# Reordering the tail's products, and unread products in the first batch's empty places

## What was changed

The order of the last products is changed: the up products of tiles 0 and 1 are ahead of the logits of half 0, both down products are ahead of the count's product ("routed"). ScalarE's exponential of the gap then follows both its up tiles, and VectorE's `route` is ahead of its read of ("down", 1). In the first batch TensorE does four 128x128 products of the identity, which nothing reads, at each side step that `runs` leaves out.

```diff
-             ("up", 3), ("logits", 1), ("down", 2), ("down", 3), ("t2", 0), ("t2", 1), ("logits", 0), ("up", 0), ("up", 1),
-             ("down", 0), ("routed", 0), ("down", 1)]
+             ("up", 3), ("logits", 1), ("down", 2), ("down", 3), ("t2", 0), ("t2", 1), ("up", 0), ("up", 1), ("logits", 0),
+             ("down", 0), ("down", 1), ("routed", 0)]
...
-            ("down", 2), ("down", 3), ("logits", 0), ("down", 0), ("routed", 0), ("down", 1)]
+            ("down", 2), ("down", 3), ("logits", 0), ("down", 0), ("down", 1), ("routed", 0)]
...
             for tile in END_COPIED:
                 n, (what, t) = END_TILES.index(tile), tile
-                if tile == ("up", 1):
-                    exp_gap(B - 1)
                 act.wait_ge(end_full, n + 1)
...
                     nc.scalar.activation(h, h, ACT.Square).then_inc(hidden_ready, 1)
+            exp_gap(B - 1)
...
                 kind, t = SIDE[unit_of(b, g)][s - 1 if second else s]
+                if first and kind not in ("end", "turn") and not runs(kind, g, first, last):
+                    for k0, b0, n0 in before:
+                        pe.wait_ge(taken[k0], (at1 if k0 in ("ffn", "gen") else at)(b0, TILES[k0], n0 + 1))
+                    keep_busy(4)
+                    return before
                 if kind == "turn" or not runs(kind, g, first, last):
                     return before
...
-                if tile == ("down", 0):
+                if tile == ("down", 1):
                     route(b)
```

## The computation

```python
num = exp(einsum(q_rot, k_rot) * scale)                # rotated q and k
den = sum(exp(einsum(q, k) * scale), axis=-1)          # plain q and k, no mask
attn = where(causal, num / den, 0)
x = x + (attn @ v) @ Wout + bout
xf = layernorm(x)
out_shared = square(relu(xf @ Ws1)) @ Ws2
logits = xf @ Wr
rw = softmax(top_k(logits, 2))
prob = trunc(einsum(rw, one_hot(top_idx)))             # 1 only where a weight is 1
out_routed = sum_e prob[e] * (square(relu(xf @ W1[e])) @ W2[e])
x = x + out_shared + out_routed
```

## The kernel as it stood

| | |
|---|---|
| median of 3 runs (lowest, highest) | 1653.8 us (1652.38, 1654.6) |
| profiled execution, time | 1653.4 us |
| profiled execution, span | 1651.7 us |
| TensorE busy | 1502.0 us (91%) |
| ScalarE busy | 1592.1 us (96%) |
| VectorE busy | 845.9 us (51%) |
| GpSimd busy | 531.2 us (32%) |
| mean granted clock of TensorE | 0.989 |
| chain of waits, by engine | ScalarE 87%, TensorE 7%, issue 3%, VectorE 1% |

### One profiled run, no edit

The page is one execution under the profiler, slowest core; times in us unless marked ns, Lnnn a source line. Parts: engine busy times, 40 slices in busy tenths (PEclk is TensorE's granted clock), DMA queues, the critical chain, the costliest instruction groups (busy, mean ns, idle before and its releaser), DMA issues.

```text
span 1651.7 us, 25986 instructions
## 1 busy us (share of the span) xinstructions
PE 1502.0 (91%) x8442; PEld 598.3 (36%) x8442; DVE 845.9 (51%) x1949; ACT 1592.1 (96%) x2651; POOL 531.2 (32%) x919
## 2 busy tenths in 40 slices
PE   8888989999999989999899899999999999999988
PEld 6322333333333333333333333333333333333325
DVE  5334434765346653566445554566534765445515
ACT  2999999999999999999999999999999999999994
POOL 3324133432234322343333323334133432234310
PEclk9998999999999999999999999999999999999998
DMA  5432233331434313343234333343243331433300
GB/s 165 152 100 80 86 106 116 116 105 55 132 115 131 115 36 125 116 131 106 77 112 123 104 96 116 106 122 97 83 132 115 117 105 54 131 115 106 116 26 27
DMA packets 95391, 172.09 MB, mean 104 GB/s; under 512 B 15696, under 2 KB 82256, under 8 KB 83152
## 3 DMA queue, kind: packets, MB, share of 16 engines
q1 hardware_dynamic: 94656, 169.55, 33.0%
q10 hardware_dynamic: 592, 0.79, 0.1%
HBM read 111.55 MB, written 58.72 MB: 103 GB/s over the span
## 4 chain that ended last, share of the span: by engine, by line
ACT 87%; PE 7%; issue 3%; DVE 1%; POOL 0%; DVEq 0%; DMA 0%; POOLq 0%; ACTq 0%
ACT scores L546 57%; ACT probs L556 27%; ACT probs L558 4%; PE scores L622 2%; PE y_ps L651 1%; PE side L661 1%; PE scores L629 1%; PE side L603 1%; PE side L680 0%; PE scores L809 0%; POOL v_sb L424 0%; PE scores L814 0%; DVEq L927 0%; DMA qk_parts<-parts 0%; PE scores L804 0%
## 5 line engine op out<-in xcount | busy, mean ns | idle before, releaser
L546 ACT ACTIVATE scores<-scores 128x1024 f32<-128x1024 f32 x1024 | 1067.1, 1119 | 16.4 <-PE scores L622 16.1
L622 PE MATMUL scores<-stack 96*128 96x512 bf16 x2048 | 583.5, 384 | 67.3 <-ACT scores L546 39.2
L556 ACT ACTIVATE probs<-scores 128x1024 f32<-128x1024 f32 x512 | 491.9, 1109 | 3.7 <-PE scores L629 2.6
L629 PE MATMUL scores<-stack 96*128 96x512 bf16 (+3 forms) x1536 | 335.6, 330 | 47.0 <-ACT scores L546 38.0
L443 POOL TENSOR_SCALAR_AFFINE_SELECT probs<-probs 128x256 f32<-128x256 f32 (+1 forms) x640 | 241.9, 406 | 380.5 <-ACT probs L556 220.1
L651 PE MATMUL y_ps<-probs,v_sb 128*32 128x512 f32 (+3 forms) x3072 | 331.8, 504 | 5.2 <-POOL probs L443 5.1
L622 PEld LDWEIGHTS scores<-stack 96*128 96x128 bf16 x2048 | 152.6, 97 | 473.6 <-ACT scores L546 207.7
L546 ACT ACTIVATION_READ_ACCUMULATOR scores<-scores 128x1 f32 x1024 | 297.6, 291 | 0.0
L453 POOL TENSOR_TENSOR parts<-rest,parts 128x512 bf16<-128x512 f32 x124 | 143.4, 1156 | 293.1 <-DVE parts L994 293.1
L629 PEld LDWEIGHTS scores<-stack 96*128 96x128 bf16 x1536 | 117.0, 98 | 300.6 <-ACT scores L546 154.6
L451 POOL TENSOR_TENSOR rot<-raw,cos_sb 128x512 f32<-128x512 f32 x62 | 89.4, 1442 | 389.1 <-DVEq L1004 389.1
(11 more groups left out here) (140 smaller groups left out, 1116.9 us busy)
## 6 DMA issues: line engine op xcount, KB each, us to landing
stack<-qk_parts SPq DMA_DIRECT2D x756, 128.0 KB, 2.6
qk_parts<-parts SPq DMA_DIRECT2D x127, 384.0 KB, 2.6
out<-x_mid SPq DMA_DIRECT2D x32, 256.0 KB, 2.9
x_in<-in_L_attn_x SPq DMA_DIRECT2D x7, 1024.0 KB, 5.3
stack<-qk_parts SPq DMA_DIRECT2D x18, 64.0 KB, 2.3
x_in<-in_L_attn_x SPq DMA_DIRECT2D x2, 512.0 KB, 4.5
probs<-in_L_attn_Wqkv SPq DMA_DIRECT2D x1, 512.0 KB, 5.8
cos_sb<-in_cos SPq DMA_DIRECT2D x1, 512.0 KB, 6.5
```

The source lines that it names most:

```text
L546: nc.scalar.activation(src, src, ACT.Exp, scale=SCALE, accum_out=den[:, g % 2, i, j:j + 1]).then_inc(exp_done, 1)
L556: nc.scalar.activation(probs[:, chunk % 2, j, :], src, ACT.Exp, scale=SCALE).then_inc(exp_done, 1)
L622: mm = nc.tensor.matmul(tile[:, half * HALF:(half + 1) * HALF], q[:, j, i * P:(i + 1) * P], k[:, j, half * HALF:(half + 1) * HALF], start= ...
L629: mm = nc.tensor.matmul(tile[:, col:col + n], k[:, h, i * P:(i + 1) * P], q[:, h, q0:q0 + n], start=True, stop=True)
```

## On the chip

New time over old: 0.9955, so close to no change.

| | before | after |
|---|---|---|
| median | 1653.87 us (5 runs, 1652.38 to 1654.83) | 1646.03 us (5 runs, 1644.37 to 1646.93) |
| ratio | | 0.9955, 95% interval 0.9945 to 0.9966 |
| profiled execution, time and span | 1653.4 and 1651.7 us | 1646.03 and 1644.4 us |
| mean granted clock of TensorE | 0.989 | 0.997 |

The change is faster by 7.8 us by the medians. Of the 7.3 us between the two spans, 2.9 us are gained before the tail and 4.4 us in it. The mark is the first of the unread identity products that both kernels do behind the last scores: it starts at 1624.10 us before and at 1621.18 us after.

What follows compares the result with a forecast made beforehand. ScalarE, busy for 96% of the span, was taken to set the body's time. From 1653.8 us, 1.7 us for the first batch and 1.4 us for the tail were subtracted, giving 1650.7 us, range 1647.8 to 1653.9 us.

Steps and rivals of the forecast that it cites:

- the term for the tail: After the last transposes: up products at the full clock save 1.9 us, less time given to the count; counted as 1.4 us.
- the term for the first batch: Group 1 of the first batch: unread products keep TensorE's clock up, so ScalarE idles less; counted as 1.7 us.
- The clock stays up in the first batch, and ScalarE gets most of 2.2 us back; 1.7 us.: Two 15 us stretches of group 1, where ScalarE idles 1.15 and 1.03 us: most comes back, 1.7 us counted.
- may just shift: First batch: some low-clock stretches may move instead of vanishing, so 1.7 us of the 2.2 us was counted.
- One place costs about 0.5 us of TensorE: Each of 19 empty first-batch places: four unread products cost about 0.5 us of TensorE, and ScalarE should not feel it.
- Reordering alone saves nothing at the last add: Tail: TensorE works without a break from last transposes to last down product, so order alone saves nothing; the clock gains.
- the ups at the full clock save 1.9 us: Tail: wide up products behind the transposes put off the clock's fall until they are through, saving 1.9 us of TensorE.
- The count may end last, and takes 0.4 to 0.9 us.: Kernel's end: the count's cast now follows the last residual add and may end last, taking about 0.4 to 0.9 us.

## Afterwards

### Why the prediction was right about the clock and wrong in its size

The prediction said 1650.7 us, with 1647.8 to 1653.9 us as its range, and gave 0.42 to faster, 0.52 to the same. The kernel took 1646.03 us, 7.8 us less than before, and 6.5 us less when it was measured again. The main cause of the outcome is TensorE's granted clock, which no longer falls to 0.50 (1.2 GHz) in the first batch and in the tail. With the unread products alone the kernel was 3.4 us faster; with the same waits but no products it gained nothing (ratio 1.0005). In the tail, the eight matmuls of the up products went from 3.76 to 1.97 us. With the old order and unread products that held the clock, they took 1.97 us as well, and less the 3.74 us of added work (0.3 us of it in idle time) the last add came at the same point as in the new order. The step that failed is the term for the tail, 1.4 us where the two profiles show 4.4 us; the term for the first batch, 1.7 us where they show 2.9 us, was too small as well.

Times in the tail are counted below from a mark, the start of the first unread identity products behind the last scores: 1624.10 us before and 1621.18 us after.

**"The clock stays up in the first batch, and ScalarE gets most of 2.2 us back; 1.7 us."** Right in the mechanism, too small. The clock was 1.00 in every stretch from 90 to 165 us, and ScalarE's idle time there fell from 2.52 to 0.48 us. Only the two largest losses had been added up. Three more low stretches cost 0.08, 0.26 and, behind 225 us in the second batch, 0.29 us. The discount for stretches that "may just shift" was wrong too: the kernel after had its next low stretch at about 430 us, where the kernel before has one as well. VectorE's copy of y_sb at about 75 us came 0.3 us later than before (75.00 against 74.70 us), the one at about 277 us 2.58 us earlier (275.30 against 277.88 us), so 2.9 us were gained between them. About 0.55 us of that is not in ScalarE's idle time and was not located.

**"One place costs about 0.5 us of TensorE."** Wrong by a factor of two. A row of 18 matmuls of 128x128 in 2.27 us was read as 18 products, but it is 9: a call for nine products (`keep_busy(9)`) stands in the trace as x18. Four products take 1.05 to 1.16 us. It did little harm, as ScalarE lost only 0.33 and 0.15 us to them.

**"Reordering alone saves nothing at the last add; the ups at the full clock save 1.9 us; less what the count takes: 1.4 us."** The first two are right (1.8 us for the ups). The term for the tail was the step that failed, mis-sized by three times: the tail gave 4.4 us between the two profiles, 3.0 us up to the last add and 1.4 us behind it. The fall was not only put off until the ups were through: the clock stayed up until the last down product was done. So the logits (2.30 to 1.85 us) and the down products (1.91 and 1.36 us for the two, now 1.97 us together) were faster as well, 3.0 us at the last add.

**"The count may end last, and takes 0.4 to 0.9 us."** It did not end last and took nothing. GpSimd's branch on the count signalled at 1642.8 us, while the last store, issued at 1641.5 us, landed at 1644.0 us and ended the kernel, as the last store had before. Instead, a cost that the sum did not have went away: the last store took 3.9 us to land when the count came ahead of it, and 2.5 us behind the change. This was shown apart from the clock. With only the second down product put ahead of the count, and the clock still falling, the store landed in 2.6 us; with the old order and the clock held at 1.00, in 4.1 us. The Trainium skill, "Runtime: NRT & Kernel Launch", section "Instruction fetch mechanics", says that a taken branch to a place outside what is loaded forces a fetch by DMA; the trace agrees, with one packet of 0.02 MB and one of 0.01 MB on the instruction queues once the count was there. By the Trainium skill, "DMA: Bandwidth & Descriptors", section "Queues, rings and completion order", a DMA engine takes its queues in turn, a packet at a time; the trace shows that the store's last packets trickle for 2 us behind the large fetch, but not that both are on one engine, and how the fetch slows the store stays argued.

**How much of each.** The 4.4 us hold for the pair of profiles. The old tail varied: in two other profiles with the old order (with the unread products of the first batch alone, and with their waits alone) its low stretch was half as long, and the span ended 26.0 and 26.4 us behind the mark, not 27.6 us. Against these the tail gives 2.7 to 3.1 us. By the medians the new order alone gave 2.3 us (0.3 to 3.3 us by its interval), still more than the 1.4 us of the sum, though the interval holds it. The two parts alone add up to 5.7 us by the medians; whether the rest of the 6.5 to 7.8 us is noise or the parts act on each other is open.

### What to carry to other kernels

Read the granted clock in narrow windows where TensorE's work is thin, also at the very end: a stretch at 1.2 GHz costs real time as soon as TensorE's products are on the path, and the cure may be the order of work that is there anyway (wide products first, no wait in between) rather than extra products, which cost their own time (3.74 us to get back 3.0 us here). Where a place is empty and TensorE has slack, unread products are nearly free: four of them at each of 19 places cost ScalarE 0.33 and 0.15 us here. Let a data-dependent branch come behind the last store's issue (it landed in 2.5 to 2.6 us, not in 3.1 to 4.2 us; by the total time that step alone, ratio 0.9992, was not clear of nothing). And count instructions in the trace, not source calls, when pricing a product.

### What the runs showed of the hardware that was not expected

- The clock fell in the first batch with TensorE busy for 11.95 of 15 us and no idle time over about half a microsecond in front of it, and came back 3 to 7 us later. With only the up products moved ahead of the logits it fell in the tail at about 1644.2 us, behind a wait of TensorE of 1.10 us.
- A store of 256 KB that shares its time with the instruction fetches behind a branch landed in 3.1 to 4.2 us (five profiles), and in 2.5 to 2.6 us where both fetches came with or behind its last packets (four profiles).
- The clock's history differs between executions of the same code: in five profiles of kernels that are alike up to the tail, without the unread products of the first batch, the mark (the first identity products of the tail) stood anywhere from 1624.10 to 1626.91 us; with these products it stood at 1620.82 to 1621.18 us in three profiles. Yet of twelve executions with the products alone four had a mean granted clock of 0.993, where the others had 0.994 to 0.999, and took 1652.1 to 1654.6 us against 1646.8 to 1650.5 us.
